# Local attention of the first block: scores as matmuls over 64 partitions, one output transpose per tile, loops unrolled

## The diff under test

The heads of a unit are now drawn four from the lower 64 channels and four from the upper 64. A score matmul reads only the 64 partitions of its half, for queries and keys both. The four heads of a score group are issued in the order 0, 2, 1, 3, so that halves and PSUM banks alternate. GpSimd makes four masked copies of the tile instead of eight, since one copy serves one head in each half. The values' output columns, the sums and the bias table are put in matching order. Both units of a tile normalise into one 128x128 output, which is transposed and copied out once, after the second. All units of this band phase are straight code (`tail = 2 * NT`), without the loop. The feed-forward blocks keep the old form (`row_groups = False`).

```diff
-        qs = m.sb("qs", [P, 2, 8, P])
+        qs = m.sb("qs", [P, 2, w.query_slots, P])
...
+        def col(h):
+            return h % 4 // 2 * 4 + 2 * (h // 4) + h % 2 if w.row_groups else h
...
-                for h in range(4 * half, 4 * half + 4):
-                    last = pe.matmul(S_of(h), qs[:, s, h, :], w.keys(u, s, h), start=True, stop=True)
+                for h in [4 * half + i for i in ((0, 2, 1, 3) if w.row_groups else range(4))]:
+                    last = pe.matmul(S_of(h), w.queries(qs, s, h), w.keys(u, s, h), start=True, stop=True)
...
-                        last = pe.matmul(psO[:, h * hd:(h + 1) * hd],
+                        last = pe.matmul(psO[:, col(h) * hd:(col(h) + 1) * hd],
...
+                if w.row_groups:                       # turn_out
+                    if s == 0:
+                        return
+                    pe.wait_ge(k.normed, u + 1 + base)
+                    wait(pe, k.finished, u - 1, base)
+                    pe.transpose(psW[:, 0:P], on[:, u // 2 % 2, 0:P], g.ident[:]).then_inc(k.turned, 2)
+                    return
...
+                if w.row_groups:                       # norm
+                    wait(dve, k.turned, u - s - 2, base)
+                    natural = on[:, u // 2 % 2, 0:P].rearrange("p (r i d) -> p r i d", r=2, i=8)[:, :, 4 * s:4 * s + 4]
+                    dve.tensor_tensor(natural, psO[:, 0:8 * hd].rearrange("p (r i d) -> p r i d", r=2, i=4),
+                                      bc(rs[:, s, :].rearrange("p (r i) -> p r i", r=2), 3, hd), ALU.mult)\
+                       .then_inc(k.normed, 1)
+                    return
...
-    w.units, w.hd, w.run, w.tail = 2 * NT, A_HD, 0, 4
+    w.units, w.hd, w.run, w.tail = 2 * NT, A_HD, 0, 2 * NT
+    w.row_groups, w.query_slots = True, 4
...
-        pool.tensor_tensor(qs[:, s], bc(tile[:, s, :], 1, 8), bc(g.hmask[:, 8 * s:8 * s + 8], 2, P), ALU.mult).then_inc(staged, 1)
+        pool.tensor_tensor(qs[:, s], bc(tile[:, s, :], 1, 4), bc(g.hmask[:, 4 * s:4 * s + 4], 2, P), ALU.mult).then_inc(staged, 1)
...
-        act.copy(g.winT[64 * s:64 * s + 64, bass.ds(half(u, s) * P, P)], psW[64 * s:64 * s + 64, 0:P]).then_inc(k.finished, 1)
+        act.copy(g.winT[:, bass.ds(half(u, s) * P, P)], psW[:, 0:P]).then_inc(k.finished, 2)
...
-    w.keys = lambda u, s, h: g.klocT[:, bass.ds(half(u, s) * P, BANDK)]
-    w.vals = lambda u, s, h, b: g.vloc[:, half(u, s) + b, (8 * s + h) * A_HD:(8 * s + h + 1) * A_HD]
+    group = lambda h: slice(64 * (h % 4 // 2), 64 * (h % 4 // 2) + 64)
+    head = lambda s, h: 8 * (h % 4 // 2) + 4 * s + 2 * (h // 4) + h % 2
+    w.queries = lambda qs, s, h: qs[group(h), s, 2 * (h // 4) + h % 2, :]
+    w.keys = lambda u, s, h: g.klocT[group(h), half(u, s) * P:half(u, s) * P + BANDK]
+    w.vals = lambda u, s, h, b: g.vloc[:, half(u, s) + b, head(s, h) * A_HD:(head(s, h) + 1) * A_HD]
...
-    hmask = (np.arange(D)[:, None] // A_HD == np.arange(A_HEADS)[None, :]).astype(f)
+    hmask = (np.arange(D)[:, None] % 64 // A_HD == np.arange(8)[None, :]).astype(f)
```

More of the change, by code:

```diff
@@ L458, in exp @@
                                           scale=scs[:, s, h:h + 1] if w.scaled else 1.0,
-                                          accum_out=sums[:, s, h:h + 1])
+                                          accum_out=sums[:, s, col(h):col(h) + 1])
                 last.then_inc(k.exped, 1)
             def keep(u, s):
+                if w.row_groups and s == 0:
+                    return
                 act.wait_ge(k.turned, u + 1 + base)
@@ L658, in stage @@
         wait_apart(pool, tile_taken, u + 1)
-        pool.tensor_tensor(qs[:, s], bc(tile[:, s, :], 1, 8), bc(g.hmask[:, 8 * s:8 * s + 8], 2, P), ALU.mult).then_inc(staged, 1)
+        pool.tensor_tensor(qs[:, s], bc(tile[:, s, :], 1, 4), bc(g.hmask[:, 4 * s:4 * s + 4], 2, P), ALU.mult).then_inc(staged, 1)
     def mask(dve, u, s, half_, out4, in4, out, masked):
+        at = 8 * s + 4 * half_
+        edge = isinstance(u, int) and (u < 2 or u >= 2 * NT - 2)
         o = out.rearrange("p (b h) n -> p b (h n)", b=2)
         i = in4.rearrange("p b h n -> p b (h n)")
-        at = 8 * s + 4 * half_
         b = g.relb[:, at:at + 4, :].rearrange("p (b h) n -> p b (h n)", b=2)
-        edge = isinstance(u, int) and (u < 2 or u >= 2 * NT - 2)
         ins = dve.scalar_tensor_tensor(o, i, scale, b, ALU.mult, ALU.add)
@@ L812, in attention_a @@
         g.edge = m.sb("edge", [P, 2, BANDK])
-        g.hmask = m.sb("hmask", [P, A_HEADS])
+        g.hmask = m.sb("hmask", [P, 8])
         ln = m.sb("ln", [P, 2])
@@ L1096, in f_window @@
     w.units, w.hd, w.run, w.tail = NT, F_HD, run, 0
+    w.row_groups, w.query_slots = False, 8
+    w.queries = lambda qs, s, h: qs[:, s, h, :]
     w.prob_offset, w.zero_queries, w.scaled = HALO_F, True, True
@@ L1715, in band_of @@
     at = np.where(inside, c - r + HALO_A, 0)
-    rows = rel_bias[at]
+    order = [8 * r + 4 * s + 2 * a + i for s in range(2) for a in range(2) for r in range(2) for i in range(2)]
+    rows = rel_bias[at][:, :, order]
     return np.ascontiguousarray(np.where(inside[:, :, None], rows, np.float32(NEG)).transpose(0, 2, 1))
```

## The computation

```python
# h: layer-normed x, S = 2048; 16 heads of 8 values; each query sees the 65 keys from -32 to +32
qh, kh, vh = (h @ wq + bq), (h @ wk + bk), (h @ wv + bv)     # split into 16 heads
for w in range(65):
    s[w] = sum_d(qh[pos] * kh[pos + w - 32]) / sqrt(8) + rel_bias[...]
    # -inf outside the sequence
attn = softmax(s)                                            # over the 65 keys
win_out = sum_w(attn[w] * vh[pos + w - 32])                  # back to S x 128
```

## The kernel as it stood

| what | before |
|---|---|
| median of 3 runs | 3564.77 us |
| profiled execution, span | 3557.3 us |
| PE busy, share of the span | 3070.5 us (86%) |
| DVE busy | 2771.8 us (78%) |
| ACT busy | 2317.7 us (65%) |
| POOL busy | 1015.9 us (29%) |
| band phase of block A | from 89 to 355 us of the span |

### Profiler output for the unedited kernel

One profiled execution on the slowest core, in us unless ns is written; L12 is line 12 of the kernel. 1 busy time (PEld: TensorE's weight loads), 2 busy tenths in 40 slices (PEclk: granted clock), 3 DMA queues, 4 the chain that ended last, 5 costly groups with the idle time before them and its releaser, 6 DMA issues. The chain is left out here.

```text
span 3557.3 us, 77282 instructions
## 1 busy us (share of the span) xinstructions
PE 3070.5 (86%) x20464; PEld 2630.3 (74%) x20464; DVE 2771.8 (78%) x5363; ACT 2317.7 (65%) x6147; POOL 1015.9 (29%) x1897
## 2 busy tenths in 40 slices
PE   4999568976897899989999799997999957986797
PEld 2999337953885788868888588885888835973696
DVE  5677686658657899979999799996999977657765
ACT  2565165656555788858888588885888845655564
POOL 2222183138212222212222122221222166127512
PEclk9999688988998999989999999999999988998898
DMA  2000000000000000000000000000000000000000
GB/s 69 1 0 1 20 0 1 0 21 0 1 11 6 4 0 0 0 6 0 0 0 0 6 0 0 0 0 6 0 0 0 0 20 1 0 11 11 1 0 23
DMA packets 28566, 19.88 MB, mean 6 GB/s; under 512 B 13620, under 2 KB 26504, under 8 KB 28296
## 3 DMA queue, kind: packets, MB, share of 16 engines
q1 hardware_dynamic: 28424, 18.29, 1.8%
HBM read 17.23 MB, written 1.05 MB: 5 GB/s over the span
## 5 line engine op out<-in xcount | busy, mean ns | idle before, releaser
L1615 ACT CAST bt_pth<-bt_psT 128x512 fp32r<-128x512 f32 x1024 | 606.4, 592 | 277.4 <-PE bt_psT L1516 277.0
L1560 DVE TENSOR_REDUCE bt_mx<-bt_psS 128x1 f32<-128x512 f32 x1024 | 700.0, 686 | 93.0 <-PE bt_psS L1509 85.6
L1608 ACT ACTIVATE bt_probs<-bt_psS,bt_nb 128x512 f32<-128x512 f32 x1024 | 717.1, 704 | 39.0 <-DVE bt_nb L1565 38.9
L1571 DVE TENSOR_TENSOR bt_ptl<-bt_psT,bt_pth 128x512 fp32r<-128x512 f32 x1024 | 679.0, 682 | 12.8 <-ACT bt_pth L1615 12.1
L1516 PE MATMUL bt_psT<-g_ident,bt_probs 128*128 128x128 f32 x4096 | 629.0, 276 | 42.4 <-DVE bt_ptl L1571 31.4
L1516 PEld LDWEIGHTS bt_psT<-g_ident,bt_probs 128*128 128x128 f32 x4096 | 482.3, 141 | 165.6 <-DVE bt_ptl L1571 71.1
L1530 PE MATMUL bt_psO<-bt_pth,b_v 128*128 128x256 f32 x2048 | 520.7, 290 | 0.0
L1508 PE MATMUL bt_psS<-b_kh,bt_qs 128*128 128x512 f32 x1024 | 476.3, 465 | 37.1 <-POOL bt_qs L1494 26.7
L1530 PE MATMUL bt_psO<-bt_ptl,b_v 128*128 128x256 f32 x2048 | 497.2, 279 | 0.0
L1489 POOL COPY bt_qf<-b_qd 128x128 f32 (+1 forms) x256 | 74.6, 291 | 1247.1 <-PE bt_psS L1509 1058.8
L1509 PE MATMUL bt_psS<-b_kl,bt_qs 128*128 128x512 f32 x1024 | 410.1, 401 | 0.0
(11 more groups left out here) (321 smaller groups left out, 6329.6 us busy)
## 6 DMA issues: line engine op xcount, KB each, us to landing
f_wqkv<-in_wqkv SPq DMA_DIRECT2D x6, 768.0 KB, 4.2
g_tab<-in_tables SPq DMA_DIRECT2D x1, 2048.0 KB, 11.3
a_relb<-in_relb SPq DMA_DIRECT2D x1, 1536.0 KB, 6.5
f_w<-in_w SPq DMA_DIRECT2D x4, 341.0 KB
f_fwo<-in_fwo SPq DMA_DIRECT2D x4, 256.0 KB
b_wp<-in_Wpost SPq DMA_DIRECT2D x8, 128.0 KB, 2.7
out_x<-g_x SPq DMA_DIRECT2D x1, 1024.0 KB, 5.1
b_wq<-in_Wq SPq DMA_DIRECT2D x5, 128.0 KB, 2.1
```

Of the source, the lines that this page charges most:

```text
L1560: dve.tensor_reduce(mx[:, s % 2, c:c + 1], psS[:, c, :], axis=AX.X, op=ALU.max).then_inc(k.maxed, 1)
L1571: dve.tensor_tensor(ptl[:, s // 2, place, s % 2, :], psT[:, q % 2, :].rearrange("p (t n) -> p t n", t=4), pth[:, s // 2, place, s % 2, :]. ...
L1608: act.activation(probs[:, s % 2, c * n * BANK:(c + 1) * n * BANK].rearrange("p (b n) -> p b n", b=n), psS[:, n * c:n * (c + 1), :], ACT.Ex ...
L1615: act.copy(pth[:, s // 2, 4 * q:4 * q + 4, s % 2, :], psT[:, q % 2, :].rearrange("p (t n) -> p t n", t=4))\
```

## Measured

The edit cost 2.3% of the run time.

With the change the kernel takes 3653.86 us (median of 4 runs, 3624.71 to 3660.0) against 3562.32 us (3559.05 to 3571.12): a ratio of 1.0234 with a 95% interval of [1.0192, 1.0275], so it is slower by some 2.3%. The profiled execution took 3659.63 us, with a span of 3657.5 us.

The account below looks back on a forecast made before the run. The prediction took TensorE to set the pace where the change acts. From 3564.8 us it subtracted 37 for scores and 2 for transposes, added 10 for height changes and 5 for VectorE's chain: 3541 us, range 3518 to 3574.

Parts of the forecast that it names:

- TensorE sets the pace in this phase: Band phase, 150 to 300 us: TensorE busy for all 150 us, VectorE 105.43 and ScalarE 90.38.
- Matmuls on the two halves run side by side: Score groups: weight loads, not columns, would limit the scores, saving 1.17 us a unit, 37 us over 32 units.
- Four changes between full and half height a unit: Band-phase units: emptying the array costs 0.64 us a unit, 20 us at worst; half, 10 us, was counted.
- The unit gets shorter on balance: TensorE's band-phase unit of 7.89 us: savings of 37 and 2 us outweigh added costs of 10 and 5 us.
- the transposes: Band phase: one output transpose of 0.11 us goes for every second unit, saving 2 us in all.
- VectorE's chain: From scores to exponentials in a unit: less slack in a shorter unit, priced at 5 us more.
- The smaller GpSimd operation, the copy and the straight code win nothing: Band phase: GpSimd operation and copy are off the path; the loop's end shows no idle TensorE time to win.
- the 0.97: TensorE's granted clock between 150 and 300 us before the change, stated with its busy time; no term in the sum.
- the strongest way to the other side: Band phase: halves don't overlap, score groups keep 174 ns, changes of form cost 20 us: 3583 us; slower by over 0.3%: 0.17.

## Review

### Why the prediction was wrong

The main cause: with the scores on 64 partitions, TensorE's granted clock is half (1.2 GHz) over nearly all of the local attention's band phase, though TensorE is busy without a gap. Between 150 and 300 us the clock is 0.52 where it was 0.97, a unit (the work of TensorE for eight heads of one tile, 32 of them in the phase) takes 13.37 us where it took 7.89, and the next phase starts 101 us later, as much as the whole profiled execution lost (100 us). With the score matmuls alone put back to 128 partitions the clock was 0.95 and the kernel took 3566.23 us against 3564.03 us before. With the 64-partition scores kept and the value matmuls widened from 8 to 48 columns over all 128 partitions the clock was 1.00, and the kernel took 3525.14 us against 3566.45 us before. Without the half-height scores the loss is gone, and with them but at full clock it turns into a gain.

Point by point:

- TensorE sets the pace in this phase: right. It is busy for 150.00 of 150 us before and after.
- Matmuls on the two halves run side by side, and the scores of four heads fall from 1.39 us to the pace of the value matmuls, 8 x 101 ns = 0.81 us: right in its kind. They measured 0.85 us at full clock. The prediction took 1.39 us for both score groups of a unit, but the second lasts 208.59 - 207.29 = 1.30 us (the rows below), so the saving is 2 x (1.345 - 0.85) = 0.99 us a unit, not 1.17. With every score on the lower half, where none can overlap, a group took 2.85 us at half clock against 1.59 us with the alternating halves. The Trainium skill, in "TensorEngine Tiling (Array Packing)", section "Key Properties", says that tiles of the array can load weights and multiply in parallel; these two numbers agree.
- Four changes between full and half height a unit, priced at half of 0.64 us: right. At full clock the value groups before and after the scores take 0.88 and 0.92 us instead of 0.81, and the transpose groups 0.56 and 0.50 us instead of 0.47 and 0.44: together 0.33 us a unit. With the scores alone put back to full height these groups had their old lengths. The same section of the Trainium skill says that a change of the tiling mode drains the array; the trace has no row of its own for it, and the 0.33 us are what the groups beside the scores lost here.
- The unit gets shorter on balance: right, at full clock, 7.18 us against 7.89. That is 23 us over 32 units; the prediction's terms for the scores, the transposes and the switches gave 37 + 2 - 10 = 29 us, and 24 after 5 us more for VectorE's chain. That 24 is so near to 23 is luck: the scores saved 32 us and not 37, and the 5 us for VectorE did not come, as TensorE was busy for 40.00 of the 40 us at full clock.
- The smaller GpSimd operation, the copy and the straight code win nothing: right. With all of the change but the height of the scores the kernel took 3566.23 us against 3564.03 us.
- The step that failed is the clock, named in passing at the start: the 0.97 was read as a property of the stretch and carried over to the changed kernel, as if it were given. The runs showed 0.52 in the same stretch. It is an outcome of what TensorE does there, and the change altered just that. The sum had no term for it, the strongest way to the other side (3583 us) was built from terms at full clock too, and the range therefore ended 80 us below the result.

The rows of the kernel before that the second and third point rest on:

```profile
206.82 0.63 PE L323 MATMUL awb_psT<-g_ident,awb_probs 128*128 128x128 f32 x4
207.29 1.47 PE L313 MATMUL awb_psS<-a_klocT,awb_qs 128*128 x8
...
209.03 0.96 PE L334 MATMUL awb_psO<-a_vloc,awb_pts 128*128 x8
```

There was a warning before the prediction. A clock of 0.97 is not 1.00: in the trace of the kernel before several stretches of 10 us within the phase stand at 0.83 to 0.92, with TensorE busy throughout, as these (PE, PEld, DVE, ACT and POOL busy, then the clock):

```profile
160.00:170.00 10.00, 10.00 (x72) 9.98 (x70) 6.35 (x12) 5.51 (x23) 2.19 (x2) 0.83 0.00 0
...
220.00:230.00 10.00, 10.00 (x75) 9.98 (x76) 5.98 (x11) 6.46 (x26) 2.30 (x3) 0.91 0.00 0
...
290.00:300.00 10.00, 10.00 (x71) 9.98 (x71) 6.42 (x11) 5.53 (x23) 2.19 (x2) 0.83 0.00 0
```

So the clock gave way now and then in this phase already, with no gap in TensorE's work to cause it, and each time the slow group was the first score group after a unit's run of transposes and value matmuls (2.91 us at 163.65, 228.44 and 293.23 us, and 1.55 us in the other units); that it would give way for good with lighter work could have been a rival with a time of its own.

The change lowers two things at once: the height of the array at work in the scores, and the time that they take in a unit (1.7 of 7.18 us at full clock, where it was 2.7 of 7.89). The lower height, with the changes of height that come with it, is enough; how much each of these two adds was not separated. With all scores on the lower 64 partitions the score groups are about as long as at full height if both are counted in clock cycles (2.85 us at half clock against 1.39 us at full), and still the clock is 0.50 throughout and the kernel took 3800.66 us. Yet neither the height of the scores nor the changes between heights hold the clock down whatever else runs: with the value matmuls wider, both stayed and the clock was 1.00. The Trainium skill, in "TensorE: Matmul & The Clock Gate", section "Part 1: The HAM clock gate", ties the clock to how busy the engine has been, and its section "Why this matters for your kernels" advises to leave no idle gaps between matmuls. If busy is read as without a gap, the clock would have stayed up here, as the engine had no gap in 280 us; the trace disagrees, and the measurement decides.

The times of the changed kernel spread over 35 us (3624.71 to 3660.0), those before over 12 us. In the profiled execution 40 us of the phase on end were at full clock; the shortest execution had a mean clock of 0.914 over its span and the longest 0.903. So the spread goes with the clock, as if more of the phase ran at full clock in one execution than in another; where in the other executions it did is not on record. The same instructions thus ran at either level, so the work of a unit alone does not settle the level; why the clock rose at 390 us and fell at 430 us in the profiled execution is open. Also open is why it came back only in part (0.84) with each score matmul issued twice, and how few added columns would be enough. Nothing smaller than 48 columns was tried.

### What to carry to other kernels

When a change makes TensorE's work in a stretch lighter in rows or columns, treat the granted clock as a result and not as a given: read it by stretch before, and where it is a little under 1.00 with the engine always busy, put the stretch at half clock among the rivals (here 32 x (13.37 - 7.89) = 175 us at worst, of which 100 came about). Matmuls with few columns can take more at almost no cost as long as the columns are not what limits them, and that can hold the clock: six times the columns cost 0.03 us a unit here and were worth 129 us to the changed kernel. After such a change compare the clock first, then the instructions.

### What the runs showed of the hardware

- Side by side, fp32 matmuls of 64 rows and 192 columns on alternate halves came every 106 ns at 2.4 GHz (0.85 us for 8), those of 128 rows every 162 to 174 ns. On one half alone they came every 356 ns at 1.2 GHz, 178 ns if halved for the clock, which is no faster than full height.
- TensorE can be without any gap for 480 us and be granted 0.50 all the time, where 16 of a unit's 64 matmul instructions for scores, transposes and values use 64 rows (all of them on one half). With the halves alternating it was 0.54 over 280 us, and then 1.00 for 40 us with the same instructions.
- Doing more raised the clock: twice the score matmuls gave 0.84 over most of the phase and 3614.8 us, six times the columns in the value matmuls 1.00 and 3525.14 us, against 0.54 and 3653.86 us without either.
- With the score matmuls doubled the clock went up and down in step with the units, 3.03 us for one score group and 1.61 us for the other, for some 200 us on end. The group at half clock was the first after the unit's run of transposes and value matmuls, as in each of the three dips between 150 and 300 us of the kernel before.
